# A graph network's running maximum: its chain of splits on ScalarE and GpSimd, with one more pair in flight

**Profiler page.** One profiled execution on the slowest core, in us unless ns is written; L12 is line 12 of the kernel. 1 busy time (PEld: TensorE's weight loads), 2 busy tenths in 40 slices (PEclk: granted clock), 3 DMA queues, 4 the chain that ended last, 5 costly groups with the idle time before them and its releaser, 6 DMA issues. The chain is left out here.

```text
span 15310.1 us, 509287 instructions
## 1 busy us (share of the span) xinstructions
PE 9308.6 (61%) x128847; PEld 7810.6 (51%) x128847; DVE 10187.6 (67%) x40218; ACT 6745.8 (44%) x18565; POOL 7147.0 (47%) x8469
## 2 busy tenths in 40 slices
PE   2288887666777756555466555565555565554543
PEld 1155555555777645555455555455554555553333
DVE  5766666666777733888525888428887348885566
ACT  0133333333333323777325777227775237773321
POOL 2377777443333256333275333373331663332775
PEclk7555555555555566555575555675555765555555
DMA  7244444998666599666498666696664996664966
GB/s 239 56 118 117 118 118 112 292 298 239 189 189 188 147 315 328 179 178 178 126 371 260 178 178 163 210 371 192 178 178 109 330 317 178 177 178 109 255 165 112
DMA packets 3431946, 3036.13 MB, mean 198 GB/s; under 512 B 1381459, under 2 KB 3180479, under 8 KB 3431475
## 3 DMA queue, kind: packets, MB, share of 16 engines
q1 hardware_dynamic: 2383549, 1501.00, 35.8%
q0 software_dynamic: 344288, 824.24, 19.6%
q10 hardware_dynamic: 703888, 708.29, 13.4%
HBM read 2048.56 MB, written 971.84 MB: 197 GB/s over the span
## 5 line engine op out<-in xcount | busy, mean ns | idle before, releaser
L1672 POOL DMA_INDIRECT own<-far_d,idx x1824 | 1726.3, 946 | 1517.2 <-DMA own_d<-rec 847.9
L1947 ACT ACTIVATE meta<-meta,score 128x128 f32<-128x128 bf16 x7296 | 2315.7, 388 | 248.9 <-DVE score L1752 248.9
L1065 POOL DMA_INDIRECT rec_d<-rec,idx x1564 | 1551.4, 992 | 710.9 <-issue 480.6
L1687 POOL DMA_INDIRECT tab<-xrow_d,idx x1216 | 1161.1, 955 | 705.1 <-POOL idx L1683 495.9
L2039 PE MATMUL p_mT<-ident,meta 128*128 128x128 f32 x1824 | 624.4, 446 | 1386.7 <-DVE meta L1762 1386.7
L1683 POOL CAST idx<-unit_of 128x2 int32 (+1 forms) x912 | 171.3, 188 | 2388.2 <-DVE work L1806 2340.8
L1105 PE MATMUL p_t<-own,hots 125*128 125x98 bf16 x10944 | 840.0, 247 | 563.8 <-DMA rec<-xea_d 221.7
L1454 PE MATMUL p_agg<-work,meta 128*128 128x49 f32 x3648 | 873.1, 414 | 354.9 <-DVE acc L1374 345.9
L1105 PEld LDWEIGHTS p_t<-own,hots 125*128 125x128 bf16 x10944 | 718.6, 120 | 674.3 <-issue 668.4
L2039 PEld LDWEIGHTS p_mT<-ident,meta 128*128 128x128 f32 x1824 | 263.5, 203 | 1504.0 <-issue 1482.7
L1454 PEld LDWEIGHTS p_agg<-work,meta 128*128 128x128 f32 x3648 | 812.1, 328 | 391.4 <-issue 390.4
(11 more groups left out here) (365 smaller groups left out, 27738.8 us busy)
## 6 DMA issues: line engine op xcount, KB each, us to landing
xrow_d<-tab ACTq DMA_DIRECT2D x1824, 196.0 KB
hots<-xohT_d SPq DMA_DIRECT2D x1824, 128.0 KB
hots<-yohT_d SPq DMA_DIRECT2D x608, 256.0 KB
hots<-yoh_d SPq DMA_DIRECT2D x608, 256.0 KB
rec<-xea_d SPq DMA_DIRECT2D x1824, 80.0 KB
row_out<-keyT_d SPq DMA_DIRECT2D x391, 256.0 KB
rec<-rec_d SPq DMA_DIRECT2D x456, 182.0 KB
big_b<-yohT_d SPq DMA_DIRECT2D x304, 256.0 KB
```

Source lines behind the costliest of these rows:

```text
L1065: pool.indirect_dma_start(out=rec_d[:, :], out_offset=bass.IndirectOffsetOnAxis(ap=idx[u][0:w, j:j + 1], axis=0), in_=rec_w[u][0:w, j, :], ...
L1672: pool.indirect_dma_start(out=own[u][:, :], out_offset=None, in_=far_rows, in_offset=bass.IndirectOffsetOnAxis(ap=idx[u][:, 2:3], axis=0)) ...
L1687: pool.indirect_dma_start(out=pair_f[u][:, g * J * KW:(g + 1) * J * KW], out_offset=None, in_=xrow_d[:, :], in_offset=bass.IndirectOffsetO ...
L1947: act.activation(masked[s][:, j, :], neg[s][:, j, :], ACT.Identity, bias=score[u][:, j:j + 1]).then_inc(l_mask, 1)
```

**Timings so far.**

| what | value |
|---|---|
| time, median of 3 runs | 15340.93 us (15340.86 to 15348.89) |
| the profiled execution's own time | 15311.91 us |
| its span | 15310.1 us |
| PE, PEld busy | 61%, 51% of the span |
| DVE busy | 67% |
| ACT busy | 44% |
| POOL busy | 47% |
| DMA | 3036.13 MB, mean 198 GB/s |

**Reference program.**

```python
h = relu(layernorm(x))                                  # 6250 nodes, 48 features; 200000 edges src, dst
gate = silu(edge_attr @ F1W + F1b) @ F2W + F2b
gate = gate + (emb[z[src]] * (emb[z[dst]] @ adapt)).sum(-1)
msg = gate * h[dst] * (cw * mj)                         # mj = node_mult[dst]
agg = segment_sum(msg, src);  tot = segment_sum(mj, src)
h = layernorm(h + agg / tot)
for i in range(4):                                      # layers
    Q, K = layernorm(h @ Wq[i]), layernorm(h @ Wk[i])
    score = (Q[src] * K[dst]).sum(-1) + 0.1 * (edge_attr * Q[src][:, :40]).sum(-1) + logm[dst]
    smax = segment_max(score, src)
    es = exp(minimum(score - smax[src], 20.0))
    aggi = segment_sum(es / segment_sum(es, src)[src] * (h @ Wm[i])[dst], src)
    h = layernorm(h + leaky_relu(concat([h, aggi]) @ Wu[i]))
# then a second graph convolution, sorted the other way round, and a residual
```

**Patch.**

- Pair stage. The six small VectorE instructions are gone from VectorE. The first and the second part are made on ScalarE (`high`, `middle`), the four others on GpSimd (`parted`). Shifting, exponent, weighing and sums of a pair come one step later, so that a step works on five pairs. The slots of pairs stay 6.
- Negative one-hots (0 or -1e30) are no longer made by ScalarE for every pair in every layer. The gate stage makes them once (`far_off`), and they are stored behind the one-hots in a table of twice the width; each pair loads both.
- Gate stage. Each group's running sum is stored to DRAM by group, and the sums of the blocks are loaded at the stage's end, as the layers do. The store of group i-4 is issued from SyncE's step i. VectorE makes the negative one-hots and the index copies (which were GpSimd's); two small copies go from VectorE to ScalarE (`others`).

```diff
-        yoh_d = dram("yoh_d", [NG, P, EG], BF16)
+        yoh_d = dram("yoh_d", [NG, P, 2 * EG], BF16)
...
             def _(sp):
                 def body(i, u):
                     if at_least(i, U):
-                        sp.wait_ge(slot_io[u], before_step(32, i, u) + before_step(32, NG, 0))
+                        sp.wait_ge(slot_io[u], before_step(48, i, u) + before_step(32, NG, 0))
                         sp.sem_inc(held, 1)
                         sp.wait_ge(g_vals, i - U + 1)
+                        sp.sem_inc(held, 1)
+                        sp.wait_ge(g_mult, i - U + 1)
                         sp.sem_inc(held, 1)
                     b = block_of(sp, 0, i)
                     sp.dma_start(rec_f[u], of_group(rec_g, i)).then_inc(rec_in[u], 16)
                     sp.dma_start(own[u][:, 0:PARTS * EMB], of_block(ei_d, b, PARTS * EMB)).then_inc(rec_in[u], 16)
-                    if at_least(i, U):
-                        keep_sums(sp, i - U, u, g_acc)
+                    if at_least(i, 4):
+                        store(i - 4, (u - 4) % U)
+
+                def store(i, u):
+                    sp.wait_ge(g_far, i + 1)
+                    sp.sem_inc(held, 1)
+                    sp.dma_start(yoh_d[ds(i, 1), :, EG:2 * EG].rearrange("a p c -> p (a c)"), far_off[u]).then_inc(slot_io[u], 16)
+                    sp.wait_ge(g_acc, i + 1)
+                    sp.sem_inc(held, 1)
+                    sp.dma_start(of_group(acc_d, i), acc[u]).then_inc(stored[u], 16)
...
                     one_hot(v, oh[u], rec_w[u], C_SRC, g_hot)
+                    v.wait_ge(g_hot, NG + i + 1)
+                    v.tensor_scalar(far_off[u], oh_t[:, u * EG:(u + 1) * EG], BIG, -BIG, ALU.mult, ALU.add).then_inc(g_far, 1)
...
+                    def parted(i, u):
+                        s = u % 2
+                        pool.wait_ge(l_max, MAXES * (i + base) + 2)
+                        pool.sem_inc(held, 1)
+                        pool.tensor_tensor(drop[s][:, :], peaks[0:NP, ds(i * G, G)], fresh[0:NP, ds(i * G, G)], ALU.add)
+                        pool.wait_ge(l_high, i + base + 1 + CHAIN)
+                        pool.sem_inc(held, 1)
+                        pool.tensor_tensor(below_hi[s][:, :], peaks[0:NP, ds(i * G + 1, G)], parts[s][:, :, 0],
+                                           ALU.subtract).then_inc(l_rem, 1)
+                        pool.wait_ge(l_mid, i + base + 1 + CHAIN)
+                        pool.sem_inc(held, 1)
+                        pool.tensor_tensor(arg[u][0:NP, GJ:GJ + G], drop[s][:, :], peaks[0:NP, ds(i * G + 1, G)], ALU.subtract)
+                        pool.tensor_tensor(parts[s][:, :, 2], below_hi[s][:, :], parts[s][:, :, 1],
+                                           ALU.subtract).then_inc(l_low, 1)
...
                         for g in range(G):
                             pool.indirect_dma_start(
                                 out=pair_f[u][:, g * J * KW:(g + 1) * J * KW], out_offset=None, in_=xrow_d[:, :],
                                 in_offset=bass.IndirectOffsetOnAxis(ap=idx[u][:, g:g + 1], axis=0)).then_inc(row_in[u], 16)
+                        if at_least(i, 4):
+                            parted(i - 4, (u - 4) % R)
...
-                    def step(i, u, now, one, two, three_):
+                    def step(i, u, now, one, two, three_, four_):      # VectorE
...
-                        if two:
-                            weigh(i - 2, b)
+                        if three_:
+                            weigh(i - 3, c)
...
-                            high(i - 1, a)
-                            fall(i - 1, a)
-                            under_high(i - 1, a)
-                            middle(i - 1, a)
-                            fallen(i - 1, a)
-                            low(i - 1, a)
                         if two:
-                            lowest(i - 2, b)
-                        if one:
-                            shifted(i - 1, a)
+                            shifted(i - 2, b)
...
-                    def step(i, u, now, one, two):
+                    def step(i, u, now, two, three_):                  # ScalarE
                         if two:
-                            highs(i - 2, b)
+                            high(i - 2, b)
+                        if three_:
+                            highs(i - 3, c)
+                        if two:
+                            middle(i - 2, b)
                         if now:
                             mask(i, u, range(0, J))
...
-                            if before(i + 1, PAIRS):
-                                negative(i + 1, (u + 1) % R)
-                        if one:
-                            exps(i - 1, a)
+                        if two:
+                            exps(i - 2, b)
```

More of the change, by code:

```diff
@@ L286, in build @@
         more_t = big_b_t[:, :, :].rearrange("p a b -> p (a b)").bitcast(BF16)
-        pair_oh = ([oh_t[:, s * G * EG:(s + 1) * G * EG] for s in range(U // G)]
-                   + [more_t[:, s * G * EG:(s + 1) * G * EG] for s in range(R - U // G)])
+        wide_t = big_a_t[:, :, :].rearrange("p a b -> p (a b)").bitcast(BF16)
+        pair_oh = ([oh_t[:, s * G * 2 * EG:(s + 1) * G * 2 * EG] for s in range(2)]
+                   + [wide_t[:, s * G * 2 * EG:(s + 1) * G * 2 * EG] for s in range(R - 2)])
         ohT2 = ([ohT_t[:, s * G * EG:(s + 1) * G * EG] for s in range(U // G)]
                 + [more_t[:, (2 + s) * G * EG:(3 + s) * G * EG] for s in range(R - U // G)])
-        oh2 = [t.rearrange("p (j n) -> p j n", j=GJ) for t in pair_oh]
+        pair_hots = [t.rearrange("p (g k j n) -> p k g j n", g=G, k=2, j=J) for t in pair_oh]
+        far_off = [wide_t[:, s * EG:(s + 1) * EG] for s in range(U)]
         own = [sb(f"own{s}", [P, PARTS * KW], BF16) for s in range(U)]
@@ L295, in build @@
         masked = [meta_t[:, s * G * EG:(s + 1) * G * EG].rearrange("p (j n) -> p j n", j=GJ) for s in range(2)]
-        neg = [meta_t[:, 2048 + s * 512:2048 + (s + 1) * 512].bitcast(BF16).rearrange("p (j n) -> p j n", j=GJ)
-               for s in range(2)]
         tops = [meta_t[:, 3072 + s * G * P:3072 + (s + 1) * G * P].rearrange("p (g n) -> p g n", g=G) for s in range(2)]
@@ L1070, in _ @@
                     pool.wait_ge(sent[u], after_all(64, STEPS, u))
[L1073 to L1081, removed]
         def sums_of_blocks(eng, k, first_b, last_b, sums_in):
@@ L1143, in build @@
         g_acc = sem("g_acc")
+        g_far = sem("g_far")
+        g_mult = sem("l_neg")
+        a_sums = sem("a_sums")
+        SUMMED = 16 + before_step(16, NG, 0)
         with nc.Block() as block:
@@ L1317, in _ @@
                 run_steps(sp, body, NG)
-                for i in range(NG - U, NG):
-                    keep_sums(sp, i, i % U, g_acc)
+                for i in range(NG - 4, NG):
+                    store(i, i % U)
+                for u in range(U):
+                    sp.wait_ge(stored[u], SUMMED)
+                sums_of_blocks(sp, 0, 0, NB // 2, a_sums)
             @block.gpsimd
@@ L1325, in body @@
                         pool.wait_ge(g_vals, i - U + 1)
+                        pool.wait_ge(g_mult, i - U + 1)
                         pool.sem_inc(held, 1)
-                    pool.tensor_copy(idx[u][:, 1:2], unit_of[0][:, ds(i, 1)]).then_inc(x_unit, 1)
                     pool.wait_ge(x_unit, NG + i + 1)
@@ L1339, in hots @@
                     if at_least(i, U):
-                        v.wait_ge(slot_io[u], before_step(32, i, u) + before_step(32, NG, 0))
+                        v.wait_ge(slot_io[u], before_step(48, i, u) + before_step(32, NG, 0))
                         v.wait_ge(g_flip_p, NG + i - U + 1)
@@ L1353, in weights @@
                     v.sem_inc(held, 1)
-                    v.tensor_copy(drow[:, ds(i * J, J)].unsqueeze(2), rec_w[u][:, :, C_DROW:C_DROW + 1])
                     v.tensor_tensor(mul, rec_w[u][:, :, C_CUT:C_CUT + 1], rows[:, :, H + EMB:GW], ALU.mult)
@@ L1366, in weights @@
                         v.wait_ge(g_agg, i - 1)
-                    v.tensor_copy(gvals[s][:, :, H:VW], rows[:, :, H + EMB:GW])
                     v.tensor_tensor(gvals[s][:, :, 0:H], tmp, rows[:, :, 0:H], ALU.mult).then_inc(g_vals, 1)
@@ L1383, in body @@
                         sums(i - 1, (u - 1) % U)
+                    if before(i + U, NG):
+                        v.tensor_copy(idx[u][:, 1:2], unit_of[0][:, ds(i + U, 1)]).then_inc(x_unit, 1)
+                for u in range(U):
+                    v.tensor_copy(idx[u][:, 1:2], unit_of[0][:, u:u + 1]).then_inc(x_unit, 1)
                 hots(0, 0)
@@ L1387, in _ @@
                 sums(NG - 1, (NG - 1) % U)
-                v.wait_ge(stored[U - 1], before_step(16, U + NG, 0))
+                v.wait_ge(a_sums, 16 * NB)
                 v.tensor_scalar(stat[:, 0, 0:NB], agg_in[:, :, H], 1.0e-8, None, ALU.max)
@@ L1412, in turned, with others @@
                     if at_least(i, U):
```

(142 more changed lines are left out.)

**Forecast.** It took a loop from first maximum to the follower's masks to bound the pair stage, and late loads the gate stage: 15341 - 675 + 260 + 35 = 14961 us, stated as 14960 us, range 14640 to 15270.

**After the run.** New time over old: 1.0041, so close to no change.

The kernel after takes 15406.76 us (median of 6 runs), against 15344.43 us for the kernel before in the same session: a ratio of 1.0041, with a 95% interval of 1.0028 to 1.0054. It is a little slower.

A forecast was written before the change was run, and what follows sets the result against it.

The forecast's parts named there:

- The gate stage would lose 260 us: Gate stage: loads wait for a running sum five groups earlier, so a group takes 4.05 us; 456 groups lose 260 us.
- Fetching the block sums at the stage's end would cost 35 us: End of the gate stage: 25 loads a queue at 1.4 us each, adding 35 us.
- The strongest way to a slower kernel: Gate stage: load latency 6.2 us, a group 5.8 us, kernel about 15760 us; a slower kernel was given chance 0.09.
- The pair stage would take 5.15 us a pair and save 675 us: Pair stage: a pair falls from 5.89 to 5.15 us, so 912 pairs save 675 us.
- The loop that was to bound it: Pair stage: from one pair's first maximum to the end of its follower's masks, 4.94 us, which the next maximum awaits.
- the 0.21 us that it put on top of the loop: Pair stage: 5.15 us was expected for a pair, where the loop itself was put at 4.94 us.
- DMA's share: Pair stage: DMA, at 0.65 of a pair's time before, carries a quarter more bytes and stays below the pair's time.
- the removed VectorE work: Pair stage: six instructions of about 0.16 us leave VectorE, about 0.7 us a pair in all.
- the removed wait for the gathered maximum: Pair stage: VectorE's wait for the gathered maximum goes too, as that has a step longer; no separate size given.

**Why the prediction was wrong.**

It forecast 14960 us and a clear gain; measured were 15407 us and a small loss.

The main cause of the measured outcome: in both stages the change makes SyncE's next loads wait for results that come later than those it waited for before, so the loads miss the work that needs them. In the gate stage this costs 0.78 us a group (with the stores moved from four groups behind to six, and nothing else, a group fell from 4.18 to 3.40 us and the kernel by 2.4% of the time before); in the pair stage it costs 0.43 us a pair (with only the wait for the wide one-hots moved from TensorE's queries to ScalarE's masks, a pair fell from 5.58 to 5.15 us and the kernel by 2.5%). Either one alone is more than the 0.41% by which the kernel got slower.

Point by point:

- The gate stage would lose 260 us, because SyncE waits for the running sum of a group before it loads the group five further on: right in its mechanism, and 49 us too small. The forecast had 5.1 us from the sum to the one-hots and 3.0 us for a body (one turn of VectorE's loop), 4.05 us a group; the trace shows 5.23, 3.01 and 4.18, and the stage lost 309 us. The forecast took the latency of a load, 2.75 us, from the kernel before, where that is also the median; after, the median is 2.93 us. The Trainium skill ("DMA: Bandwidth & Descriptors", section on the anatomy of one DMA) gives about 2 us as the fixed part of a DMA issued by GpSimd, most of it spent on the receipt of the last write. These loads come from SyncE's queue, and the measured 2.93 us, from the issue of the second load with 24 KB to the one-hots, is longer; how much of it is a fixed part and how much queueing behind the first load's 182 KB, no run here separates.
- Fetching the block sums at the stage's end would cost 35 us: right, 34.5.
- The strongest way to a slower kernel that it named, a load latency of 6.2 us, did not happen: the latency is those 2.93 us. The kernel got slower by a way that the forecast did not name.
- The pair stage would take 5.15 us a pair and save 675 us: the step that failed. It took 5.58 us and saved 279. The loop that was to bound it was near the truth: 4.94 us had been worked out from one pair's first maximum to the end of its follower's masks, and undisturbed steps take 5.06 from score to score. With the wait for the wide one-hots moved off the queries the stage takes 5.15; that this is the forecast to the hundredth is partly luck, as the forecast gave no reason for the 0.21 us that it put on top of the loop. What the prediction put at nothing is the wait of TensorE's queries (the matmuls that fetch a query for each edge) for the loads of their pair, which count on one semaphore. A step more between load and sums, with the slots still six, moves the load's start a step later: SyncE issues a pair's first load 0.24 us after the sums of the pair six before, in both kernels. The last and widest load had been issued 10.3 to 11.1 us before the queries of its pair; after, it was 3.9 to 5.2 us with the wait, and 3.26 us (median) where the queries do not wait for it, while its last packet ends some 3.75 us after the issue. How late the loads are issued is read from the traces; no run gave the stage a seventh slot. With half of the bytes of that load left out a pair still took 5.43 us.
- The forecast compared DMA's share with the pair's time (0.65 and a quarter more) and concluded that DMA stays below the limit. That was right of the rate: 256 GB/s were moved once the wait was gone, for 239 with it. But a load can come late in a queue that is not full, and a share does not show this.
- That the removed VectorE work and the removed wait for the gathered maximum would count is shown in the undisturbed steps, 5.06 us for 5.78. The small loss for one more pair to drain and fill, 2 to 5 us between two layers, was left out of the sum; it is part of 30 us outside the terms of the forecast.

What each thing gives back was measured alone; both together were not run.

**What to carry to other kernels.**

When a pipeline is made one step deeper, count each buffer's slots again: from the instruction that frees a slot to the first reader of its next filling there must be time for the issues and the landing, and one more stage with the same slots takes a whole step off that. In a queue that issues in order, a store that waits for a result is also a wait for every load behind it, so put it as many groups back as its slots allow. One semaphore for several loads makes the earliest reader wait for the largest one; give a load that is needed later its own.

**What the runs showed of the hardware.**

Small operations on GpSimd took longer than on VectorE. The subtractions of 125 x 2 values, of the kernel after (busy us, mean ns of one):

```profile
L1716 POOL TENSOR_TENSOR below_hi<-peaks,parts 125x2 f32<-125x2 bf16 x70 | 37.1, 530 | 10.6 <-ACT parts L1956 9.4 <-issue 0.9
L1720 POOL TENSOR_TENSOR arg<-drop,peaks 125x2 f32<-125x2 f32 x70 | 32.8, 469 | 69.4 <-ACT parts L1960 69.4
...
L1721 POOL TENSOR_TENSOR parts<-below_hi,parts 125x2 bf16<-125x2 f32 x69 | 13.2, 191 | 0.0
```

On VectorE, before, the same three took 163, 154 and 164 ns. On GpSimd the two that stand behind a semaphore wait in the program take 530 and 469 ns, and the one that follows its neighbour without one 191 ns; an addition of the same size, also behind a wait, takes 350 ns. The Trainium skill ("GPSIMD Engine Reference", section on elementwise work side by side) has each GpSimd instruction pass two dispatch hops in software where VectorE has one; that would fit with the longer times, but why the ones behind a wait are the long ones was not tested.
